# Four edits to a fused mixer and two attention layers: quartered C-B products, transposed rstd, spread preparation, later mixer ends

**Profile.** One profiled execution on the slowest core, in us unless ns is written; L12 is line 12 of the kernel. 1 busy time (PEld: TensorE's weight loads), 2 busy tenths in 40 slices (PEclk: granted clock), 3 DMA queues, 4 the chain that ended last, 5 costly groups with the idle time before them and its releaser, 6 DMA issues.

```text
span 1018.3 us, 28762 instructions
## 1 busy us (share of the span) xinstructions
PE 954.1 (94%) x11010; PEld 706.5 (69%) x11010; DVE 828.2 (81%) x1621; ACT 702.0 (69%) x1238; POOL 648.2 (64%) x509
## 2 busy tenths in 40 slices
PE   5999999999987699999999999999999999999987
PEld 2766666766666477777777776877877777777765
DVE  3578878877788778888888889888888888888863
ACT  4687688678764458676686776867767678676663
POOL 1434643553457776787787787877878778787730
PEclk9799999999997899999999999999999999999999
DMA  3400000000003011010010101001101111011000
GB/s 112 133 5 6 2 6 5 5 4 6 9 20 96 17 23 27 18 32 18 23 28 17 33 18 28 23 22 28 28 16 42 30 24 38 18 43 28 23 17 21
DMA packets 21026, 27.82 MB, mean 27 GB/s; under 512 B 3292, under 2 KB 13084, under 8 KB 20508
## 3 DMA queue, kind: packets, MB, share of 16 engines
q1 hardware_dynamic: 20892, 25.98, 10.0%
HBM read 8.18 MB, written 2.10 MB: 10 GB/s over the span
## 4 chain that ended last, share of the span: by engine, by line
PE 56%; POOL 14%; DVE 11%; issue 10%; ACT 7%; DMA 1%; SPq 0%; POOLq 0%; DVEq 0%; ACTq 0%
PE f_bank L1117 13%; PE m_G L458 6%; POOL f_ssq L1553 5%; PE f_bank L1303 5%; PE f_bank L1160 4%; PE f_bank L1326 4%; POOL f_rot L1557 4%; PE m_Y L344 3%; POOL f_rot L1544 3%; DVE f_hT_rest L1599 3%; PE f_bank L1288 2%; DVE f_ssq L1739 2%; ACT m_CT L556 2%; PE f_bank L1280 2%; PE m_diff L475 2%
## 5 line engine op out<-in xcount | busy, mean ns | idle before, releaser
L1544 POOL TENSOR_TENSOR f_rot<-f_rot,f_by_sin 128x512 f32<-128x512 f32 x128 | 169.6, 1329 | 115.5 <-DVE f_by_sin L1732 115.5
L624 POOL TENSOR_SCALAR_AFFINE_SELECT m_AG<-m_AG 128x512 f32<-128x512 f32 x128 | 97.4, 785 | 147.2 <-DVE m_AG L792 146.4
L1553 POOL TENSOR_TENSOR f_ssq<-f_ssq,half_neg 128x16 f32<-128x16 f32 x64 | 187.6, 2931 | 5.3
L1557 POOL TENSOR_TENSOR f_rot<-f_rot,f_ssq 128x1024 f32<-128x1024 f32 x64 | 121.9, 1905 | 10.0 <-POOL f_ssq L1553 1.3
L792 DVE TENSOR_TENSOR m_AG<-m_G,m_decay 128x512 f32<-128x512 f32 x128 | 82.5, 686 | 39.0 <-PE m_G L458 36.8
L1783 DVE TENSOR_REDUCE f_top<-f_bank 128x4 f32<-128x512 f32 x128 | 87.8, 686 | 24.8 <-PE f_bank L1326 24.8
L1729 DVE TENSOR_TENSOR f_rot<-f_bank,f_cos 128x512 f32<-128x512 f32 x128 | 87.6, 684 | 18.7 <-ACT f_sq L1445 18.7
L1445 ACT ACTIVATE f_sq<-f_bank 128x512 f32<-128x512 f32 x128 | 76.1, 594 | 36.0 <-PE f_bank L1117 29.1
L1458 ACT ACTIVATE f_V_here<-f_bank 128x512 f32<-128x512 f32 x64 | 38.4, 600 | 87.9 <-PE f_bank L1117 87.9
L1117 PE MATMUL f_bank<-f_wqkv_first,f_hT_first 128*128 128x512 f32 x192 | 94.9, 494 | 0.0
L1785 DVE TENSOR_TENSOR f_less<-f_bank,f_top 128x512 f32<-128x512 f32 x128 | 88.5, 692 | 4.4
(11 more groups left out here) (171 smaller groups left out, 2440.1 us busy)
## 6 DMA issues: line engine op xcount, KB each, us to landing
f_V_prev<-f_V_here SPq DMA_DIRECT2D x112, 130.0 KB, 2.3
f_w<-wf SPq DMA_DIRECT2D x2, 1557.0 KB, 7.3
X<-x SPq DMA_DIRECT2D x8, 256.0 KB, 2.9
out<-X SPq DMA_DIRECT2D x7, 256.0 KB, 2.6
m_w_whole<-wm SPq DMA_DIRECT2D x1, 1096.0 KB, 6.8
m_of_i<-m_cum_parts SPq DMA_DIRECT2D x48, 8.0 KB
m_of_j<-m_cum_parts SPq DMA_DIRECT2D x48, 8.0 KB
const<-consts SPq DMA_DIRECT2D x1, 720.0 KB, 4.3
```

The costliest lines, as they stand in the source:

```text
L624: pool.affine_select(ag, ag, pattern=[[0, NT], [1, P]], compare_op=ALU.is_ge, fill=0.0, base=0, channel_multiplier=-1).then_inc(causal_don ...
L1544: pool.tensor_tensor(rot[:, u % 2, part], rot[:, u % 2, part], by_sin[:, part], ALU.add).then_inc(rot_done[0], 1)
L1553: pool.tensor_tensor(rnorm[:, :], ssq_c[:, :], half_neg[:, :], ALU.pow).then_inc(rnorm_done[0], 1)
L1557: pool.tensor_tensor(heads, heads, rnorm[:, :].unsqueeze(2).broadcast_to([P, 2 * HEADS, DH]), ALU.mult).then_inc(unit_done[0], 1)
```

**Old kernel.**

| | us |
|---|---|
| median of 3 runs | 1018.58 (1018.29 to 1019.85) |
| the profiled execution: its time, its span | 1020.33, 1018.3 |
| busy in the span: PE, PEld | 954.1, 706.5 |
| busy in the span: DVE, ACT, POOL | 828.2, 702.0, 648.2 |
| chain that ended last: PE, POOL, DVE, issue, ACT | 56%, 14%, 11%, 10%, 7% |

**Reference program.**

```python
cum = cumsum(logA)                                  # over the tokens
A_ss = where(causal, exp(cum_i - cum_j), 0)         # i: target, j: source
G = einsum('bihn,bjhn->bhij', Cm, Bm)
Y = einsum('bhij,bjhc->bihc', A_ss * G, X)
x = x + (gate * Y) @ W_out.T + b_out
```

```python
q, k, v = split(shift_token(x) @ wqkv)              # 8 heads of 64
q, k = rotary(l2norm(q) * q_scale, l2norm(k) * k_scale)
x = x + local_attention(q, k, v) @ wo               # windows of 64 tokens
h = layernorm(shift_token(x)) * lg + lb
a, g = split(h @ w1 + b1)
x = x + (a * gelu(g)) @ w2 + b2
```

**Modification.** Four edits. (1) `products` splits every chunk of G by halves of the sources: the first 64 sources are multiplied with all 128 targets, the last 64 with the last 64 targets only, so that the quarter of G that the mask clears isn't computed. Each part is a product of its own, and `g_full` counts four in a batch instead of two. (2) The row of rstd, spread over the partitions, is made by a transpose of the broadcast column instead of by a product with the identity. (3) The preparation of w1 and of layer 1's weights and tables moves from two places after whole sequences into single pieces at the third tile of successive sequences of layer 0. (4) The steps that end the mixer's last sequence sit later: on DVE at the end of the tile, on PE and POOL in later tiles.

```diff
@@ products
-                    for e in range(2):
-                        r, p = slice(NS * e, NS * e + NS), ORDER[2 * k + e] // 2
-                        mm = pe.matmul(psG[e][:, cols], BT[r, p, cols], CT[r, p, cols], start=True, stop=True)
-                        if c == NT - 1:
-                            mm.then_inc(g_full[1], 1)
+                    for h in range(2):
+                        of = slice(c * P + 64 * h, c * P + 64 * h + 64)
+                        for e in range(2):
+                            r, p = slice(NS * e, NS * e + NS), ORDER[2 * k + e] // 2
+                            to = slice(c * P + 64 * h, (c + 1) * P)
+                            mm = pe.matmul(psG[e][64 * h:64 * h + 64, to], BT[r, p, of], CT[r, p, to], start=True,
+                                           stop=True)
+                            if c == NT - 1:
+                                mm.then_inc(g_full[1], 1)
@@ mixer, VectorE
-                    has(dve, g_full, s, 2 * k + 2)
+                    has(dve, g_full, s, 4 * k + 4)
@@ half("rstd"), TensorE
-                    mm = pe.matmul(bank[:, t * P:(t + 1) * P], rstd[:, t:t + 1].broadcast_to([P, P]), ident,
-                                   start=True, stop=True)
+                    mm = pe.transpose(bank[:, t * P:(t + 1) * P], rstd[:, t:t + 1].broadcast_to([P, P]), ident)
@@ layers, ScalarE: first_part_w1 is cut in two, its second part is split_w1
-        def after(l, s):
-            if (l, s) == (0, 0):
-                first_part_w1(0)
-            elif s == 1 and l + 1 < DEPTH:
-                act.wait_ge(w_loaded, 16 * (DEPTH - 1))
-                for n in range(3):
-                    first_part_wqkv(l + 1, n)
-                first_part_w1(l + 1)
+        def prepare(l, s):
+            if l == 0:
+                if s == 0:
+                    first_part_w1(0)
+                elif s == 1:
+                    split_w1(0)
+                elif s < 5:
+                    act.wait_ge(w_loaded, 16 * (DEPTH - 1))
+                    first_part_wqkv(1, s - 2)
+                elif s == 5:
+                    first_part_w1(1)
+                elif s == 6:
+                    split_w1(1)
...
+            if t == 2:
+                prepare(l, s)
             f_slot(l, s, t, "C", half)
@@ layers, VectorE
         def after(l, s):
-            if (l, s) == (0, 0):
-                rest_of_w1(0)
-            elif s == 1 and l + 1 < DEPTH:
-                for n in range(3):
-                    rest_of_wqkv(l + 1, n)
-                rest_of_w1(l + 1)
+            if s == 1 and l + 1 < DEPTH:
                 first_bias(l + 1)
-                tables(l + 1)
+        def prepare(l, s):
+            if l == 0:
+                if s in (2, 6):
+                    tables(1, (0 if s == 2 else 1,))
+                elif 2 < s < 6:
+                    rest_of_wqkv(1, s - 3)
+                elif s == 7:
+                    rest_of_w1(1)
...
             f_slot(l, s, t, "A", half)
+            if t == 2:
+                prepare(l, s)
...
+            mixer_end(dve_end, l, s, t, "end")
+            if (l, s, t) == (0, 1, 2):
+                rest_of_w1(0)
@@ the ends of the mixer: TensorE, GpSimd, VectorE
-            ends_of |= {(0, 0, 0, "C"): ends["quarter"], (0, 0, 1, "B"): ends["out"], (0, 1, 0, "C"): ends["turn"]}
+            ends_of |= {(0, 0, 0, "C"): ends["quarter"], (0, 0, 1, "B"): ends["out"], (0, 1, 1, "C"): ends["turn"]}
...
-            ends_of |= {(0, 0, 3, "B"): ends["norm"]}
+            ends_of |= {(0, 1, 0, "B"): ends["norm"]}
...
-            ends_of |= {(0, 0, 0, "C"): ends["combine"], (0, 0, 1, "B"): ends["out"], (0, 0, 1, "C"): ends["sums"],
-                        (0, 0, 2, "B"): ends["squares"], (0, 0, 3, "B"): ends["variance"], (0, 1, 0, "C"): ends["norm"]}
+            ends_of |= {(0, 0, 0, "C"): ends["combine"], (0, 0, 1, "B"): ends["out"], (0, 0, 1, "end"): ends["sums"],
+                        (0, 0, 2, "end"): ends["squares"], (0, 0, 3, "end"): ends["variance"], (0, 1, 0, "end"): ends["norm"]}
```

More of the change, by code:

```diff
@@ L169, in mixer_phase @@
     diff_full, decay_done = counted("diff_full", MH), counted("decay_done", MH)
-    g_full, ag_done, y_full = counted("g_full", MH), counted("ag_done", MH), counted("y_full", MH)
+    g_full, ag_done, y_full = counted("g_full", 2 * MH), counted("ag_done", MH), counted("y_full", MH)
     causal_done = counted("causal_done", MH)
@@ L1362, in first_part_w1, with split_w1 @@
             act.activation(w1s[:, :], w[l][:, F_1:F_1 + 2 * HID], ACT.Copy, scale=vec[:, l, 6:7]).then_inc(w1s_done, 1)
+        def split_w1(l):
             act.wait_ge(w1s_done, l * 3 + 1)
@@ L1433, in main @@
         def main():
-            over_layers(act, tile, after)
+            over_layers(act, tile)
             finish()
@@ L1581, in rest_of_w1, with tables @@
                               ALU.subtract).then_inc(w1s_done, 1)
-        def tables(l):
-            for i in range(2):
+        def tables(l, of=(0, 1)):
+            for i in of:
                 scale = scales[:, l, i:i + 1, :].broadcast_to([P, NT, DH])
```

**Effect.** New time over old: 0.9898, so faster.

| | before | after |
|---|---|---|
| median, us | 1019.22 (4 runs, 1018.29 to 1022.59) | 1009.63 (4 runs, 1007.12 to 1011.31) |
| profiled execution: time, span | 1020.33, 1018.3 | 1010.72, 1008.9 |
| PE busy | 954.1 | 942.0 |

The ratio is 0.9898, with a 95% interval of 0.9865 to 0.9931: the kernel is faster by 9.6 us by the medians, 7 to 14 by the interval. The forecast was 1003 us, in a range of 994 to 1013.

The account below looks back on a forecast made before the run. The prediction took TensorE to bound the kernel, with three of four edits on a path that sets the end. Its terms were 1018.6 - 5 - 6.5 - 4 = 1003 us, with a range of 994 to 1013.

Parts of the forecast that it names:

- three of the four edits act on a path that sets the end: Whole kernel: C-B products, row of rstd and layer 1's preparation were to give 5, 6.5 and 4 us.
- TensorE sets the pace: Between 700 and 800 us TensorE is busy for 98.82 us, so time taken from it should come back nearly whole.
- this term at 6.5 us: Row of rstd: transposes save 0.5 us in each of 15 whole sequences, 7.5 us, of which 6.5 were counted.
- About 0.08 us per batch of G: Mixer's C-B products, in a loop of PE and VectorE: about 0.08 us less in each of 64 batches, 5 us.
- The quadrants (tiles of 64 by 64) run beside each other: G in the mixer: first-half quadrants keep 128 columns and set the length; 64 columns saved in the others buy little.
- Spreading the preparation, and the mixer's ends, 4 us: VectorE's burst at 393.93 us and PE's idling at the mixer's end: spreading this work should give 4 us.
- The way to the other side: Mixer's G: second-half products don't run beside the first's, 64 batches add 28 us, kernel ends at 1036; slower overall: 0.06.

**Why the prediction was nearly right, and where it was not.**

The kernel got faster by 9.6 us (1019.22 to 1009.63, ratio 0.9898, 0.9865 to 0.9931); the forecast was 1003 us, 15.5 us faster, in a range of 994 to 1013. Direction and range held, and the size was over-stated by six microseconds. The main cause of the gain is that four separate pieces of 1.4 to 3.5 us were taken off the path, none of which dominates; the intervals of three of them exclude no gain. Each edit alone on the kernel before gave, by the ratios: the quartered products 2.4 us (0.9976), the transposed row of rstd 3.1 us (0.9970), the spread preparation 3.5 us (0.9966), the later ends of the mixer 1.4 us (0.9986, with an interval that just reaches no gain). The sum is 10.4 us, which is also what the ratio of the changed kernel gives. By the medians the four are 2.7, 3.2, 3.1 and 2.8 us. The forecast had counted 5, 6.5 and 4 us, the last for both the preparation and the mixer's ends: two terms were about twice too large, and the range was wide enough to take both. It also said that three of the four edits act on a path that sets the end; each of the four gave something, the later ends least surely.

**TensorE sets the pace, so what is taken from it comes back nearly whole.** This is the step that failed. The busy share of PE, TensorE's matmul, of 98.8% between 700 and 800 us is an average. With the transposed row alone, the distance between two sequences fell by 0.51 us in the later part of layer 1, all of what PE saved, but only by 0.12 to 0.25 us in layer 0. There GpSimd's inverse root of the lengths of q and k took more of the chain of waits, 14.3% instead of 7.1% over three sequences and 9.5% instead of 7.1% over three others, so by the chain that engine, close behind PE, took over the pace; no run made GpSimd faster to test it. The forecast put this term at 6.5 us; 3.1 us (0.7 to 5.3) were measured.

**About 0.08 us per batch of G (the products of C with B, 8 batches in each of 8 sequences), 64 batches, 5 us.** The gain on PE was about right (1.16 us a batch became 1.09), the count of batches that give it back was not. The loop of G and VectorE, which the prediction named, doesn't end where PE's record ends: VectorE began to read 1.20 to 1.21 us after G's start before, and 1.22 us after it with the quarters. So the batches in that loop gained nothing (2.64 us from G to G before, 2.65 or 2.66 after). Only the four of eight batches whose step PE sets gained 0.07 us each, 0.28 us a sequence. That makes 2.2 us at most; from sequence 1 to the end of the mixer the traces show 1.4 us, as the last sequence gains nothing, and alone on the kernel before 2.4 us were measured (1.1 to 3.9). With the products of the last 64 sources left out, VectorE began after 1.13 us instead of 1.22: with them G is ready 0.09 us later, and this took back what the narrower form gained. Why they delay it, no run shows.

**The quadrants (tiles of 64 by 64) run beside each other, and the first half of the sources sets the length.** Right for the length on PE, by two runs: with all 128 target columns for the last 64 sources as well the kernel took 1010.12 us (changed kernel 1009.63) and a batch 1.10 us instead of 1.09; with the last 64 sources left out a batch was still 1.09 us. So the 64 columns saved, which the edit is named for, are worth nothing that the times can show. The gain is that of the form, four tiles of 64 by 64 instead of two of 64 by 128: with all columns kept it alone brought a batch from 1.16 to 1.10 us. The Trainium skill, "TensorEngine Tiling (Array Packing)", section "Key Properties", says that different tiles can execute weight loads and products in parallel; these traces agree, with 32 instructions in 1.09 us where 16 took 1.16 before.

**Spreading the preparation, and the mixer's ends, 4 us.** The forecast said that the burst of preparation on VectorE lies on the chain, that PE idles while the mixer's last sequence is finished, and that VectorE's spare time takes most of what is moved. This held, and the term was a little too small. From the mixer's last G to the second row of rstd the changed kernel takes 125.1 us, where it was 130.0, a gain of 4.9 us (with the transposed row alone this stretch was 129.8, so the transposes have little of it). The later ends alone shortened it to 126.7 us and the spread preparation alone to 125.8. So the two overlap: 3.3 and 4.3 us alone, 4.9 together. In front of the first row of rstd PE waits 2.31 us for GpSimd in the changed kernel, against 0.22 us before, 0.21 with the later ends alone and 1.18 with the spread preparation alone. The clock has a part in it too: round the first row it was 0.83 in the changed kernel's trace and 1.00 in that of the kernel with the last 64 sources left out, and from the first row to the second they took 43.8 and 42.3 us. So up to 1.5 us of the overlap can be the clock's. And the moved pieces are not free: with them alone six later sequences of layer 0 took 249.2 us instead of 248.2, and in the changed kernel this just eats what the transposes gave there (247.0 with the transposes alone, 248.2 in the kernel before and in the changed kernel).

**The way to the other side**, that the second half's products would come after the first's and add 28 us, was given little weight because the attention scores showed 32 such instructions in 1.04 us. That was the right row to read: 64 columns more in the second half cost 0.01 us a batch. The 0.9 us of a batch that this way halves stands in no row ahead of the prediction; the starts of a batch's 16 products lie 0.89 us apart in the trace of the kernel before (176.04 to 176.93 us), and the record of the batch is 1.16 us.

What stays open: whether the shares add up exactly. The intervals of the single edits are 2.7 to 4.6 us wide, so in the times an overlap of one or two microseconds between them would not be seen; the traces, one execution of each kernel, show the overlap named above.

**What to carry to other kernels.**

The length of a record on PE doesn't tell when its result is ready: here it fell by 0.07 us, and the reader began 0.01 to 0.02 us later. For a loop of two engines measure from the start of the product to the start of its reader, and from one product to the next, and count in how many turns which engine waits. A busy share near 99% says that PE is the limit on average; before counting a saving as whole, look at which engine comes second in the chain of each kind of sequence. When tiles run side by side, look at the longest: here 64 columns fewer in the others were worth 0.01 us a batch. Whether the order in which the tiles are issued brings the result forward was not tried. And before two traces are compared stretch by stretch, compare the granted clock in each stretch.

**What the runs showed of the hardware.**

The clock that TensorE was granted in its first busy stretch differed from execution to execution, though the program text was the same up to there. The stretch from 25 to 50 us in the kernel before:

```profile
25.00:50.00 25.00, 24.85 (x311) 17.72 (x305) 12.60 (x21) 15.94 (x29) 11.25 (x15) 0.78 0.42 135
```

with the later mixer ends alone, whose program up to there is the same:

```profile
25.00:50.00 25.00, 25.00 (x241) 17.45 (x237) 9.24 (x15) 15.31 (x28) 9.77 (x13) 0.62 0.42 135
```

With the spread preparation alone, where it is the same too, the clock in that stretch was 0.93.

The granted clock was 0.78, 0.62 and 0.93 on average, a mixture of the levels 1.2 and 2.4 GHz. From the first G of the first sequence to the first G of the second these three took 38.1, 40.3 and 35.6 us. That is up to 4.7 us in the span for no reason in the code, half of the effect under study; comparing traces from sequence 1 on took that part out. With the later ends alone, the four executions whose mean granted clock was 0.977 to 0.980 took 1019.6 to 1020.1 us, and the six with 0.984 to 0.990 took 1015.3 to 1016.6. In the execution with the quarters alone the clock also fell to 0.50 from 140 to 145 us, after five microseconds in which PE was busy for 4.23, at a cost of 2.6 us; the kernel before was busy for 4.27 of the same five microseconds and kept the full clock.

The clock fell again where PE idled between 310 and 400 us: between the mixer's last G and the second row of rstd it was 0.91 on average in the kernel before, 0.93 in the changed kernel and 0.94 with the last 64 sources left out. The distances given above contain these differences; comparing from sequence 1 on doesn't take them out.

A product of FP32 of 128 by 128 by 128 showed as two instructions and four of them took 1.13 us; four transposes of the same size showed as one each and took 0.62 us.
